# From the output projection to the experts: residual in PSUM, token tiles pipelined, table loads moved

### What is the reference?

```python
mod = (silu(c) @ wmod).reshape(B, 6, 1, 512)
sa, ca, ga, sb, cb, gb = (mod[:, n] for n in range(6))
# ga, gb: sign kept, size at least 0.25
h = layernorm(x) * (1 + ca) + sa
x = x + ga * attention(h, W_qkv, b_qkv, W_out, b_out)      # 16 heads, rope, causal
h = layernorm(x) * (1 + cb) + sb
gate = einsum('btd,edf->ebtf', h, Wg); gate[:2] += h @ Ga @ Gb
up   = einsum('btd,edf->ebtf', h, Wu); up[:2]   += h @ Ua @ Ub
mid = silu(gate) * up
out = einsum('ebtf,efd->ebtd', mid, Wd); out[:2] += mid @ Da @ Db
x = x + gb * einsum('bte,ebtd->btd', router(h, Wr), out)
```

### Which lines change?

The sum of the attention's part and the residual is written back to the projection's PSUM banks, and statistics and normalisation read it there; ACT copies it to `own` in SBUF later, after the modulations, and the up matmuls of the first expert wait for those copies before they reuse the banks. The two token tiles go through residual, statistics, deviation and normalisation in an interleaved order, each with a deviation of its own. The transposes' results lie in two banks per tile; of each tile ACT modulates chunks 0 and 1 and DVE chunks 2 and 3, straight from PSUM, first into `h2_hi`, then again into `h2`. The low-rank high passes of both experts run first and wait chunk by chunk, and the low passes follow. One-element activations of Exp, Sqrt and Silu are placed ahead of the first use of each function. Declarations of semaphores and of the tile `spare` are left out below.

```diff
         BK, BQ, BS, BT, BM = 0, 1, 2, 5, 7
-        BV, BO, BH = (7, 0), 2, (5, 1)
+        BV, BO, BH = (7, 0), 2, ((5, 4), (1, 0))
+
+        normed = lambda t, c: ps[:, BH[t][c // 2], (c % 2) * P:(c % 2 + 1) * P]
         BG, BU, BD = 0, 2, 4
...
                             act.wait_ge(pair_done, u // 3 - 1)
                         nc.scalar.activation(probs[:, (u // 3) % 2, u % 3, :], ps[:, BT + u % 2, :], ACT.Exp, scale=SCALE)\
                           .then_inc(p_ready, 1)
+
+                def table_of(function):
+
+                    nc.scalar.activation(spare[:, :], eps[:, :], function)
                 def deviation(n, tiles):
                     act.wait_ge(mv_done, n)
...
                 qk_high(2)
                 scale_mod(10)
                 scale_mod(11)
+                table_of(ACT.Exp)
                 add_bias(3)
                 max_rows(0)
                 values(3)
...
                     o_high(g - 1)
                     for k in pieces:
                         high(k)
+                table_of(ACT.Sqrt)
                 o_high(NG - 1)
                 for k in range(11, EARLY):
                     high(k)
-                deviation(NT + NQ, slice(0, NQ))
+                for t in range(NQ):
+                    deviation(NT + t + 1, slice(t, t + 1))
                 act.wait_ge(mod_read, 2)
-                act.wait_ge(h2t_ready, 1)
-                for c in range(NC):
-                    o_ = 2 * NC + c
-                    nc.scalar.activation(h2[:, c, 0:P], ps[:, BH[0], c * P:(c + 1) * P], ACT.Identity, scale=modT[:, o_ + NC:o_ + NC + 1],
-                                         bias=modT[:, o_:o_ + 1]).then_inc(h2_act, 1)
-                act.wait_ge(h2_act, NC)
-                nc.scalar.activation(h2_hi[:, :, 0:P], h2[:, :, 0:P], ACT.Copy).then_inc(h2_hi_done, 1)
-                act.wait_ge(h2_done, NC)
-                nc.scalar.activation(h2_hi[:, :, P:2 * P], h2[:, :, P:2 * P], ACT.Copy).then_inc(h2_hi_done, 1)
+                for t in range(NQ):
+                    act.wait_ge(h2t_ready, t + 1)
+                    for dst, done in ((h2_hi, h2_hi_act), (h2, h2_act)):
+                        for c in range(2):
+                            o_ = 2 * NC + c
+                            nc.scalar.activation(dst[:, c, t * P:(t + 1) * P], normed(t, c), ACT.Identity,
+                                                 scale=modT[:, o_ + NC:o_ + NC + 1], bias=modT[:, o_:o_ + 1]).then_inc(done, 1)
+                for t in range(NQ):
+                    act.wait_ge(xn_done, NT + t + 1)
+                    nc.scalar.activation(own[:, t, :], ps[:, BO + t, :], ACT.Copy).then_inc(own_kept, 1)
+                table_of(ACT.Silu)
                 for e in range(NL):
                     lora_high(("ag", e))
                 for k in batch(-1):
...
                 def residual(t):
                     dve.wait_ge(out_ready, t + 1)
                     dve.wait_ge(own_biased, t + 1)
-                    V.tensor_tensor(own[:, t, :], own[:, t, :], ps[:, BO + t, :], ALU.add).then_inc(x2_done, 1)
+                    V.tensor_tensor(ps[:, BO + t, :], own[:, t, :], ps[:, BO + t, :], ALU.add).then_inc(x2_done, 1)
                 def sums_of(t):
                     dve.wait_ge(x2_done, t + 1)
-                    statistics(0, t, own[:, t, :])
+                    statistics(0, t, ps[:, BO + t, :])
                 def moments(t):
                     aggregate(NT + t + 1, t)
                 def second_norm(t):
-                    if t == 0:
-                        over_deviation(2, slice(0, NQ))
-                    normalise(xn2[:, t, :], own[:, t, :], t)
+                    over_deviation(2 + t, slice(t, t + 1))
+                    normalise(xn2[:, t, :], ps[:, BO + t, :], t)
+
+                def h2_modulate(t):
+                    dve.wait_ge(h2t_ready, t + 1)
+                    for dst, done in ((h2_hi, h2_hi_dve), (h2, h2_dve)):
+                        for c in range(2, NC):
+                            modulate(1, c, dst[:, c, t * P:(t + 1) * P], normed(t, c)).then_inc(done, 1)
                 def h2_low(t):
                     tok = slice(t * P, (t + 1) * P)
-                    dve.wait_ge(h2_hi_done, t + 1)
+                    dve.wait_ge(h2_act, 2 * (t + 1))
+                    dve.wait_ge(h2_dve, 2 * (t + 1))
                     V.tensor_tensor(h2_lo[:, :, tok], h2[:, :, tok], h2_hi[:, :, tok].bitcast(f32), ALU.subtract).then_inc(h2_lo_done, 1)
-                for stage in (residual, sums_of, moments, second_norm):
-                    for t in range(NQ):
-                        stage(t)
+                residual(0)
+                sums_of(0)
+                residual(1)
+                moments(0)
+                sums_of(1)
+                second_norm(0)
+                moments(1)
+                second_norm(1)
                 dve.wait_ge(mod_read, 2)
-                dve.wait_ge(h2t_ready, 2)
-                for c in range(NC):
-                    modulate(1, c, h2[:, c, P:2 * P], ps[:, BH[1], c * P:(c + 1) * P]).then_inc(h2_done, 1)
-                for t in range(NQ):
-                    h2_low(t)
+                h2_modulate(0)
+                h2_modulate(1)
+                h2_low(0)
+                h2_low(1)
                 per = lambda t: t[:, :].rearrange("p (n e) -> p n e", e=NE)
                 tok = lambda k: r_sum[:, k, :].unsqueeze(2).broadcast_to([P, NQ, NE])
...
                           [(h2_hi[:, c, tok], h2_lo[:, c, tok], wr_hi[:, c * NE:(c + 1) * NE], wr_lo[:, c * NE:(c + 1) * NE])
                            for c in range(NC)]).then_inc(lg_ready, 1)
-                def low_rank(key, weight, cols, rhs, low_ready=None):
+                def low_rank_high(key, weight, cols, rhs, chunk_ready=None):
                     wh, wl = chunked(hi(weight)[:, cols], NC), chunked(lo(weight)[:, cols], NC)
                     dst = ps[:, LORA_BANK[key], 0:Q]
                     for c in range(NC):
-                        mm(dst, wh[:, c, :], rhs[0][:, c, :], start=c == 0, stop=False)
-                        mm(dst, wl[:, c, :], rhs[0][:, c, :], start=False, stop=False)
-                    if low_ready:
-                        low_ready()
+                        if chunk_ready:
+                            chunk_ready(c)
+                        mm(dst, wh[:, c, :], rhs[:, c, :], start=c == 0, stop=False)
+                        mm(dst, wl[:, c, :], rhs[:, c, :], start=False, stop=False)
+
+                def low_rank_low(key, weight, cols, rhs):
+
+                    wh = chunked(hi(weight)[:, cols], NC)
                     for c in range(NC):
-                        last = mm(dst, wh[:, c, :], rhs[1][:, c, :], start=False, stop=c == NC - 1)
+                        last = mm(ps[:, LORA_BANK[key], 0:Q], wh[:, c, :], rhs[:, c, :], start=False, stop=c == NC - 1)
                     last.then_inc(lora_ready, 1)
                 def gate_up(e, half):
...
                         wait_low(pe, INDEX[w])
                         if n >= 2:
                             pe.wait_ge(read, n - 1)
+                        elif m:
+                            pe.wait_ge(own_kept, n + 1)
                         wh, wl = chunked(hi(w), NC), chunked(lo(w), NC)
                         for f in range(2):
                             cols = slice(f * P, (f + 1) * P)
...
                         wait_low(pe, INDEX[("ad", e)])
                         if e == 1:
                             pe.wait_ge(acc_done, 1)
-                        low_rank(key, ("ad", e), slice(0, F), (mid_hi[:, e % 2], mid_lo[:, e % 2]))
+                        low_rank_high(key, ("ad", e), slice(0, F), mid_hi[:, e % 2])
+                        low_rank_low(key, ("ad", e), slice(0, F), mid_lo[:, e % 2])
                     if e >= 2:
                         pe.wait_ge(acc_done, NQ * (e - 1))
                     for t in range(NQ):
...
                 for t in range(NQ):
                     pe.wait_ge(xn_done, NT + t + 1)
                     for c in range(NC):
-                        last = nc.tensor.transpose(ps[:, BH[t], c * P:(c + 1) * P], xn2[:, t, c * P:(c + 1) * P], ident)
+                        last = nc.tensor.transpose(normed(t, c), xn2[:, t, c * P:(c + 1) * P], ident)
                     last.then_inc(h2t_ready, 1)
-                pe.wait_ge(h2_hi_done, NQ)
                 for e in range(NL):
                     wait_low(pe, INDEX[("ag", e)])
-                    low_rank(("ag", e), ("ag", e), slice(0, F), (h2_hi, h2_lo), lambda: pe.wait_ge(h2_lo_done, NQ))
+                    low_rank_high(("ag", e), ("ag", e), slice(0, F), h2_hi, lambda c: pe.wait_ge(h2_hi_dve if c >= 2 else h2_hi_act, c % 2 + 3))
+                pe.wait_ge(h2_lo_done, NQ)
+                for e in range(NL):
+                    low_rank_low(("ag", e), ("ag", e), slice(0, F), h2_lo)
                 for stage in ffn_stages()[NL:]:
                     if stage[0] == "gu":
```

(6 more changed lines are left out.)

### What does the profiler show before the change?

One profiled execution on the slowest core, in us unless ns is written; L12 is line 12 of the kernel. 1 busy time (PEld: TensorE's weight loads), 2 busy tenths in 40 slices (PEclk: granted clock), 3 DMA queues, 4 the chain that ended last, 5 costly groups with the idle time before them and its releaser, 6 DMA issues.

```text
span 300.4 us, 4990 instructions; the slowest of 8 cores (295.8 to 300.4 us)
## 1 busy us (share of the span) xinstructions
PE 254.6 (85%) x1596; PEld 217.6 (72%) x1596; DVE 180.5 (60%) x283; ACT 140.5 (47%) x226; POOL 157.8 (53%) x79
## 2 busy tenths in 40 slices
PE   0085995998994999327999999999999999999994
PEld 0073785785772777217888878979899999989983
DVE  1466697896799774663843676552555547382155
ACT  1363773258472564742562721834718173634100
POOL 5077445472559033590364730893968769393400
PEclk9999999799998999955999999999999999999999
DMA  5999669799798040272136361277474746340001
GB/s 134 246 323 317 206 209 213 263 271 270 194 254 288 1 142 8 92 225 97 70 107 245 78 203 70 73 220 268 142 284 137 253 143 234 143 142 0 2 0 70
DMA packets 16297, 49.86 MB, mean 166 GB/s; under 512 B 1808, under 2 KB 3088, under 8 KB 16272
## 3 DMA queue, kind: packets, MB, share of 16 engines
q1 hardware_dynamic: 16272, 49.55, 52.7%
HBM read 45.88 MB, written 3.67 MB: 165 GB/s over the span
## 4 chain that ended last, share of the span: by engine, by line
PE 74%; DVE 8%; DMA 6%; issue 5%; ACT 3%; SPq 1%; POOL 1%; DVEq 0%; ACTq 0%; POOLq 0%
PE ps L1007 19%; PE ps L1008 17%; PE ps L1009 17%; PE ps L1132 4%; DMA xv<-in_x 3%; DMA stk<-qk_scratch 2%; PE ps L1077 2%; PE ps L1194 2%; PE ps L1137 2%; PE ps L1017 1%; PE ps L1103 1%; PE ps L1079 1%; DMA qk_scratch<-qkh 1%; PE ps L1165 1%; PE ps L1111 1%
## 5 line engine op out<-in xcount | busy, mean ns | idle before, releaser
L347 POOL TENSOR_TENSOR w_lo<-raw,w_hi 128x1024 fp32r<-128x1024 f32 (+1 forms) x43 | 114.1, 2682 | 81.8 <-ACT w_hi L444 81.8
L1007 PE MATMUL ps<-hx,w_hi 128*128 128x256 f32 (+1 forms) x288 | 85.8, 298 | 3.7 <-DVE hx L674 3.7
L1008 PE MATMUL ps<-hx,w_hi 128*128 128x256 f32 (+1 forms) x288 | 83.4, 290 | 0.0
L1009 PE MATMUL ps<-hx,w_lo 128*128 128x256 f32 (+1 forms) x288 | 83.3, 289 | 0.0
L444 ACT ACTIVATE w_hi<-raw 128x1024 fp32r<-128x1024 f32 (+1 forms) x62 | 60.3, 1031 | 1.5 <-DMA raw<-in_pieces 1.5
L1007 PEld LDWEIGHTS ps<-hx,w_hi 128*128 128x128 f32 x288 | 54.9, 191 | 8.2 <-issue 5.6
L1008 PEld LDWEIGHTS ps<-hx,w_hi 128*128 128x128 f32 x288 | 55.0, 191 | 0.9
L1009 PEld LDWEIGHTS ps<-hx,w_lo 128*128 128x128 f32 x288 | 54.9, 191 | 0.9
L637 DVE TENSOR_TENSOR w_lo<-raw,w_hi 128x1024 fp32r<-128x1024 f32 x19 | 34.4, 1818 | 19.2 <-ACT w_hi L444 18.8
L535 ACT ACTIVATE stk<-probs 128x512 fp32r<-128x512 f32 x16 | 10.1, 632 | 40.1 <-DVE probs L791 40.1
L1009 PE MATMUL ps<-w_hi,stk 128*128 128x512 f32 x72 | 28.5, 395 | 0.0
(11 more groups left out here) (180 smaller groups left out, 439.2 us busy)
## 6 DMA issues: line engine op xcount, KB each, us to landing
raw<-in_pieces SPq DMA_DIRECT2D x72, 512.0 KB, 4.5
qk_scratch<-qkh SPq DMA_DIRECT2D x8, 384.0 KB, 4.5
stk<-qk_scratch SPq DMA_DIRECT2D x6, 256.0 KB, 5.6
stk<-qk_scratch SPq DMA_DIRECT2D x3, 384.0 KB, 4.4
xv<-in_x SPq DMA_DIRECT2D x4, 256.0 KB, 5.9
trig<-in_trig SPq DMA_DIRECT2D x1, 768.0 KB, 8.7
stk<-qk_scratch SPq DMA_DIRECT2D x6, 128.0 KB, 6.2
hx<-qk_scratch SPq DMA_DIRECT2D x2, 256.0 KB, 6.2
```

Source lines behind the costliest of these rows:

```text
L347: nc.gpsimd.tensor_tensor(*split_low(pool, k)).then_inc(lo_pool, 1)
L1007: mm(out_ap, l_hi, r_hi, start=start and n == 0, stop=False)
L1008: mm(out_ap, l_hi, r_lo, start=False, stop=False)
L1009: last = mm(out_ap, l_lo, r_hi, start=False, stop=stop and n == len(parts) - 1)
```

### What were the times without the change?

| | before |
|---|---|
| time, median of 2 runs (lowest to highest) | 302.29 us (301.52 to 303.07) |
| the profiled execution: its time | 301.94 us |
| its span on the slowest core, 2 (all cores) | 300.4 us (295.8 to 300.4) |
| granted TensorE clock, mean by core | 0.941 to 0.968 |
| busy: PE, DVE, ACT, POOL | 254.6, 180.5, 140.5, 157.8 us |
| chain that ended last, by engine | PE 74%, DVE 8%, DMA 6%, issue 5%, ACT 3% |

### Did it help?

New time over old: 0.9816, so faster.

| | before | after |
|---|---|---|
| time, median (lowest to highest) | 302.64 us, 10 runs | 296.77 us, 11 runs (295.48 to 299.04) |
| ratio after to before, 95% interval | | 0.9816 [0.9776, 0.9855] |
| profiled execution: time, span of its slowest core | 301.94, 300.4 us (core 2) | 297.71, 296.2 us (core 4) |
| first residual to first low-rank matmul, all 8 cores | 12.68 to 12.71 us | 7.84 to 7.86 us |
| first residual to first gate matmul, mean of 8 cores | 17.76 us | 12.93 us |

The kernel became faster by 1.8%, 5.6 us by the ratio. The row on the first low-rank matmul is the main finding: the stretch that the change acts on is 4.84 us shorter on every core to within 0.03 us, and the last row says that nothing of it is lost again behind the first gate matmul, where TensorE is the limit: from 138 to 292 us it was busy for 153.85 of 154 us (core 4).

A forecast was written before the change was run, and what follows sets the result against it. It took the kernel to be bound here by a latency chain, not throughput. 302.3 less 5.7 (low-rank pass earlier) less 0.8 (Exp load) is 295.8 us; it predicted 295.5 us, range 292.0 to 298.5.

The forecast's parts named there:

- a chain of waits: From the output projection's end (124.6 us) almost to the kernel's end, waits run over TensorE; time saved there should reach the end.
- the early Exp load: Exp table load at 71.08 us lies on the chain, TensorE waited 0.85 us behind it; counted as 0.8 us saved.
- The way through the stretch: Between output projection and experts: tiles normalised at 128.2 and 129.7, transposes until 130.9, first low-rank matmul near 131.5 us.
- the normalisation from PSUM: Second norm on VectorE: 3.73 us for two reading SBUF becomes an estimated 1.3 us for both reading PSUM.
- The low-rank pass: Low-rank matmuls ahead of the first expert: done at 136.5 us instead of 142.2, 5.7 us less.
- the Sqrt load: Table load ahead of the second norm's deviation: its 1.28 us moves into ScalarE's idle time.
- the modulations: Behind the transposes: the second tile's modulation, 1.37 us on VectorE, is shared by two engines.
- Why the normalisations were slow: Second norm before the change: 3.73 us for one instruction pair that reads SBUF while GpSimd is busy.
- The clock: Around the low-rank pass: halved at about 129 us, back at about 142.6; assumed to fall again, else some 3 us more saved.
- The fear: Scattered small matmuls keep the clock down, the first expert's gate and up matmuls run at half speed; time 304 us.

### Why was the prediction nearly right, and which terms were off?

The main cause of the measured 5.6 us is the stretch between the output projection and the experts: from the first residual to the first low-rank matmul it shrank from 12.69 to 7.85 us on every core, and from the first gate matmul to the end it took 158.3 us in the mean before and 158.4 after. In the stretch, two normalisations that read SBUF had stood behind GpSimd's operations; they now read PSUM and do not, a table load ahead of them is gone, and the modulations behind them are shared by two engines. The mean core reached the stretch some 0.6 us sooner, behind the early Exp load. The prediction had said that a chain of waits bounds this stretch and that what it gives up reaches the end; both were so. It gave 295.5 us in a range of 292.0 to 298.5, and 296.77 us was measured; the move of 1.8% lies just short of the 2% that it held likelier. Its terms came to 6.5 us, and its time was 0.3 us below their sum without a reason; 5.6 us were measured.

- **The way through the stretch.** Counted from the first residual, it had the tiles normalised at 4.1 and 5.7 us, the transposes done at 6.9 and the first low-rank matmul at 7.5 us; measured were 4.3, 5.9, 7.2 and 7.85 us. The term mis-sized was the normalisation from PSUM, put at 1.3 us for both tiles after another operation of that size, the residual's addition (0.69 us), and measured at 0.81 us each. By the end of the second one this had cost 0.27 of the 0.4 us.
- **The low-rank pass.** It was to be done 5.7 us earlier, and was by some 4.85 us in the mean. Of the difference 0.4 us lie ahead of the pass, as just said. A further 0.2 us comes of a wait that the prediction did not have: on four of the eight cores the low halves, which VectorE makes from two SBUF tiles, took 3.48 us instead of 1.28 us behind GpSimd, TensorE waited some 0.57 us for them, and the pass took 5.5 us; on the others it took 4.7 to 5.1 us, and 5.0 was forecast. The last 0.2 us is that the prediction reckoned from a core where the pass had taken 5.46 us; on two of the eight it had taken 4.6 and 4.7. The wait on core 0 of the changed kernel:

```profile
L922 DVE TENSOR_TENSOR hx<-probs,hx x2: 679/1780/2880, 127.4 to 130.2; 128x512 fp32r<-128x512 f32 x2
...
131.04 1.18 PE L1195 MATMUL ps<-hx,w_hi 128*128 128x256 f32 x8 [0.57 <-DVE hx L922]
```

- **A list of separate savings.** The prediction listed the Sqrt load (1.28 us), the normalisations (3.73 to 1.3 us) and the modulations as things that go away; its 5.7 us came from walking along the new path, not from adding the list, and rightly so, as the savings do not add. The three table loads put early in the kernel before left the stretch at 12.7 us, since the normalisations from SBUF ended with the same GpSimd operations as ever and simply took 5.03 us instead of 3.73. Undone one at a time in the changed kernel, the shared modulations with high halves straight from PSUM were worth 1.65 us, the early Sqrt load 1.43, the residual in PSUM 0.80 and the interleaving 0.12. These add up to 4.0 of the 4.84 us; the rest belongs to no single part. That the load and the SBUF reads had stood in the way together would explain it; the changed kernel without both was not run.
- **Why the normalisations were slow.** That GpSimd was busy beside them was said without proof. It is shown now: with the residual back in SBUF and GpSimd held, each took 0.55 us (fewer transfers ran then too, but the same line took 0.54 us in the first norm beside DMA engines busy for 98%); with GpSimd working, 0.78 and 1.64 us in the changed kernel and 1.25 and 2.56 us in the kernel before. Beside GpSimd each of them ended 0.28 to 0.29 us behind the end of a GpSimd operation, whenever it had started, on all eight cores of the kernel before, of the kernel before with the table loads early, and of the changed kernel with the residual back in SBUF; from PSUM it took 0.81 us on all eight cores with GpSimd at work. The Trainium skill, page "SBUF — State Buffer", section "SBUF: two separate sides", says that VectorE and GpSimd share a pair of ports as an exclusive lock: a VectorE operation in a two-port mode, or one with two SBUF inputs against a GpSimd operation that reads SBUF, and a GpSimd operation each keep it for the whole instruction, and the later one blocks. The trace agrees: started 1.27 us earlier, the two normalisations took 5.03 us and ended with the same GpSimd operations.
- **The early Exp load.** It was counted at 0.8 us. At the third transposed score tile 1.09 us were gained on every core (6.77 to 5.68 us, one core of before at 7.97). Further on the gain blurs: from the last rope tile to the first residual the mean of eight cores went from 56.75 to 56.11 us, with single cores between 54.5 and 59.8. Most of this scatter goes with a later wait of TensorE for VectorE's split of the row maxima; on the three cores of either kernel where that wait was 2.2 us, the way took 55.3 us before and 54.5 after, which are the 0.8 us. With the three loads put early in the kernel before, the spans of cores 0 to 3 became shorter by 1.8 us, some 0.9 us either way, though the stretch gave nothing; what came on top of the 0.8 us there stays open.
- **The clock.** It was assumed to fall again to half, and did: by the windows it was 0.50 from about 130.6 to 137.4 us on the slowest core. The saving of some 3 us for a clock that stays up was rightly left out of the sum.
- **The fear.** That small matmuls would keep the clock down into the first expert did not come true: it was back at 1.00 by 138 us.

### What carries over to other kernels?

A VectorE operation from SBUF that takes several times its usual duration and ends just behind a GpSimd operation (here 0.28 us) is probably waiting for it: look up the same line where GpSimd is idle, and either read from PSUM or place the GpSimd work elsewhere, looking at what it will stand under next. Ahead of such an operation a saving can be worth nothing until the wait is taken away, as with the table loads here (a stretch of 12.69 us without them and 12.70 with them), so savings on one chain are priced together, on the new chain, and not one by one from the old one. When every core shows the same stretch to 0.03 us, one profile of a part undone decides what the times alone cannot.

### What did the runs show of the hardware that was not expected?

- The wait for GpSimd is not a matter of the size of VectorE's work: operations on 128x8 elements, 0.17 us elsewhere, also took over 2 us beside GpSimd's weight pieces, and TensorE waited 2.2 to 4.5 us for them, core by core. The timeline of the kernel before, core 2, has GpSimd's weight pieces and, in the second block, VectorE's split of the row maxima:

```profile
89.33 4.64 POOL L347 TENSOR_TENSOR w_lo<-raw,w_hi 128x1024 fp32r<-128x1024 f32 x2 [3.02 <-ACT w_hi L444]
```

```profile
89.34 2.36 DVE L706 CAST mx_rows<-mx 128x8 fp32r<-128x8 f32 x1
91.81 2.19 DVE L708 TENSOR_TENSOR mx_rows<-mx,mx_rows 128x8 fp32r<-128x8 f32 x1
```

- GpSimd waits too: on the four cores of the changed kernel where the low halves took 1.28 us, its five weight pieces took 12.8 us, and 11.6 us where they took 3.48. The difference lies in the fifth piece, 3.56 us (core 4) against 2.36 (core 0).
- A table load cost its 1.28 us and little more: with the early Sqrt load alone left out of the changed kernel, the load stood ahead of the first deviation, which started 0.01 us after its end, and the stretch from the first residual to the first low-rank matmul grew by 1.43 us in all. The Trainium skill, page "ScalarE: Activation LUTs", section "What ACT_TABLE_LOAD costs", gives 1.28 us for the load, which agrees, and a drain of about 1.38 us beside it, which did not show here.
